# A hardware loop over heads in a grouped convolution: rounds of eight heads in place of two

**Trace summary.** The page is one execution under the profiler, slowest core; times in us unless marked ns, Lnnn a source line. Parts: engine busy times, 40 slices in busy tenths (PEclk is TensorE's granted clock), DMA queues, the critical chain, the costliest instruction groups (busy, mean ns, idle before and its releaser), DMA issues. The chain is left out here.

```text
span 3286.9 us, 73345 instructions
## 1 busy us (share of the span) xinstructions
PE 3042.2 (93%) x28192; PEld 2069.6 (63%) x28192; DVE 1949.9 (59%) x3459; ACT 1397.3 (43%) x2097; POOL 1241.7 (38%) x848
## 2 busy tenths in 40 slices
PE   3999999999999997999999999999977999999999
PEld 1556565665656665878888888788853555545554
DVE  7666665666665553454444444444547788777873
ACT  2636455463636344554554555455512222222220
POOL 4133130414223125544554454455445444444430
PEclk9999999999999998999999999999978999999999
DMA  6585656656484548666665666666433334434331
GB/s 201 167 253 149 197 175 193 186 161 212 138 246 116 192 154 190 156 153 144 158 162 139 141 162 158 142 155 160 101 105 117 111 118 137 132 132 135 110 116 71
DMA packets 310011, 504.93 MB, mean 154 GB/s; under 512 B 20528, under 2 KB 203952, under 8 KB 297392
## 3 DMA queue, kind: packets, MB, share of 16 engines
q1 hardware_dynamic: 309680, 500.09, 54.4%
HBM read 277.06 MB, written 222.95 MB: 152 GB/s over the span
## 5 line engine op out<-in xcount | busy, mean ns | idle before, releaser
L1695 PE MATMUL bank<-o_XQ,o_w 128*128 128x512 f16 x2304 | 517.7, 383 | 4.4 <-POOL o_XQ L1345 4.0
L993 POOL TENSOR_TENSOR c_Xv<-c_Pv,c_Xv 128x1088 f16<-128x1088 f32 x128 | 275.6, 2187 | 576.6 <-ACT c_Xv L1011 576.6
L116 PE MATMUL bank<-c_W5k,c_Xk 128*128 128x128 f16 x2048 | 355.0, 221 | 54.5 <-issue 33.0
L1695 PEld LDWEIGHTS bank<-o_XQ,o_w 128*128 128x128 f16 x2304 | 225.2, 98 | 274.2 <-issue 10.3
L117 PE MATMUL bank<-c_W5k,c_Xk 128*128 128x128 f16 x2048 | 354.8, 221 | 0.0
L118 PE MATMUL bank<-c_W5k,c_Xk 128*128 128x128 f16 x2048 | 354.8, 221 | 0.0
L116 PE MATMUL bank<-c_W5v,c_Xv 128*128 128x128 f16 x2048 | 350.9, 219 | 3.6 <-issue 3.6
L117 PE MATMUL bank<-c_W5v,c_Xv 128*128 128x128 f16 x2048 | 350.9, 219 | 0.0
L118 PE MATMUL bank<-c_W5v,c_Xv 128*128 128x128 f16 x2048 | 350.8, 219 | 0.0
L116 PE MATMUL bank<-d_XH,d_wqh 128*128 128x512 f16 x768 | 294.2, 383 | 30.0 <-DVE d_XL L523 12.3
L117 PE MATMUL bank<-d_XH,d_wql 128*128 128x512 f16 x768 | 294.1, 383 | 0.0
(11 more groups left out here) (179 smaller groups left out, 8147.5 us busy)
## 6 DMA issues: line engine op xcount, KB each, us to landing
grids<-d_G SPq DMA_DIRECT2D x48, 2312.0 KB, 12.0
c_Pk<-grids SPq DMA_DIRECT2D x32, 1156.0 KB, 8.3
c_Pv<-grids SPq DMA_DIRECT2D x32, 1156.0 KB, 13.7
c_Pq<-grids SPq DMA_DIRECT2D x32, 1156.0 KB, 17.6
d_X<-xp SPq DMA_DIRECT2D x32, 1024.0 KB, 13.3
d_XR<-xp SPq DMA_DIRECT2D x64, 512.0 KB, 4.2
x1a<-d_XR SPq DMA_DIRECT2D x64, 512.0 KB, 5.9
qconv<-c_Q SPq DMA_DIRECT2D x256, 128.0 KB, 6.4
```

Source lines behind the costliest of these rows:

```text
L116: nc.tensor.matmul(out, wh, mh, start=start, stop=False)
L993: pool.tensor_tensor(rows_of_blocks(kind, odd, i, 1), grid_rows(kind, odd, i), rows_of_blocks(kind, odd, i, 0), ALU.subtract).then_inc(spl ...
L1695: ins = nc.tensor.matmul(ps(("c", i))[:], w1[:, tap * 2 + kt, mt * 128:(mt + 1) * 128], view(XQ[par], kt * PADW * PADW + (8 * n + tap // 3 ...
```

**Starting point.**

- three timed runs, median: 3295.0 us (3286.52 to 3296.12)
- the profiled execution's own time: 3288.72 us
- its span, first to last instruction: 3286.9 us
- TensorE busy, mean granted clock: 3042.2 us (93%), 0.975
- VectorE, ScalarE, GpSimd busy: 1949.9, 1397.3, 1241.7 us
- instructions in the span: 73345
- instruction queues of the DMA: 260 + 71 packets, 4.26 + 0.58 MB

**Computes.**

```python
# layer 0
qkv = _conv2d(x, w_qkv)                              # 768 channels
agg = _conv2d(qkv, w_dw, groups=3 * td, pad=2)       # 5 x 5, depthwise
agg = _conv2d(agg, w_pw, groups=3 * HEADS)           # 8 -> 8 within a head
ms = jnp.concatenate([qkv, agg], axis=1)
ms = ms.reshape(B, -1, 3 * DIM, H * W).transpose(0, 1, 3, 2)
q, k, v = jnp.split(ms, 3, axis=-1)
q, k = jax.nn.relu(q), jax.nn.relu(k)
v = jnp.pad(v, ((0, 0), (0, 0), (0, 0), (0, 1)), constant_values=1.0)
kv = jnp.einsum('bgnd,bgne->bgde', k, v)
out = jnp.einsum('bgnd,bgde->bgne', q, kv)
out = out[..., :-1] / (out[..., -1:] + EPS)
...
x = x + _conv2d(out, w_proj)
# layer 1
x = x + conv3x3_quantised(_gn(x), weight, bias)
```

**Patch.** In `phase_conv` the loop of every engine goes over rounds of eight heads: three passes of eight heads, and the last eight heads behind the loop, in place of fifteen passes of two heads and the last two. The order of the heads, the buffers, the instructions of a head and the waits between engines are the same.

```diff
     NB, bank, R = K.NB, K.bank, K.R
     PAIRS = NB // 2
+    ROUND = 8
...
         def heads(e, body):
-            with e.Fori(0, HEADS // 2 - 1) as hp:
-                for odd in range(2):
-                    body(e, hp, odd, 2 * hp + odd, True)
-            for odd in range(2):
-                body(e, HEADS // 2 - 1, odd, HEADS - 2 + odd, odd == 0)
+            with e.Fori(0, HEADS // ROUND - 1) as r:
+                for i in range(ROUND):
+                    body(e, r * (ROUND // 2) + i // 2, i % 2, r * ROUND + i, True)
+            for h in range(HEADS - ROUND, HEADS):
+                body(e, h // 2, h % 2, h, h < HEADS - 1)
...
-                with sp.Fori(0, HEADS // 2 - 1) as hp:
-                    for odd in range(2):
-                        body(sp, odd, 2 * hp + odd)
-                body(sp, 0, HEADS - 2, further=False)
-                body(sp, 1, HEADS - 1, following=False, further=False)
+                with sp.Fori(0, HEADS // ROUND - 1) as r:
+                    for i in range(ROUND):
+                        body(sp, i % 2, r * ROUND + i)
+                for h in range(HEADS - ROUND, HEADS):
+                    body(sp, h % 2, h, following=h < HEADS - 1, further=h < HEADS - 2)
```

**Estimate beforehand.** The prediction took TensorE to set the pace in the convolution. From 3295.0 us it took off 33 to 39 us (32.8 us of idling at pass ends, up to 6 us of clock), expecting 3259 us, between 3245 and 3276.

**After the run.** Faster: a run takes 1.5% less time than it did.

The kernel with rounds of eight takes 3244.69 us (median of four runs, 3243.92 to 3246.13) against 3295.56 us for the kernel before (four runs, 3286.52 to 3296.39): ratio 0.9852, 95% interval 0.9835 to 0.9870, so about 50.9 us less. The profiled execution took 3244.9 us, its span is 3243.1 us. That is 43.8 us less than the span before; the profiled execution before was one of the quicker ones of its kernel.

A forecast was written before the change was run, and what follows sets the result against it.

The forecast's parts named there:

- Where the change acts, TensorE sets the pace: Grouped convolution: TensorE is busy all the window at full clock in ordinary stretches; other engines mostly wait.
- Fifteen idle places are fifteen ends of passes, 2.73 us each; twelve go, 32.8 us: TensorE in the convolution: 41.0 us idle without releaser is fourteen jumps back and one exit; three remain, saving 32.8 us.
- If a third of the ends of passes cost 1.5 us of clock, fewer of them give another 6 us at most: TensorE after a pass ends: clock 0.63 for four microseconds loses 1.5 us; twelve fewer ends save at most 6 us.
- The seam might be work that grows with the body: Top of TensorE's loop body: work growing with heads, three times four times 4.4 us, 53 against 41, about 3307 us; slower: 0.04.
- Nothing else changes: Matmuls, transfers and waits otherwise stay as they are; other engines' savings at pass ends lie in slack.

**Why the prediction was right about the jumps and short on the whole.**

The main cause of the measured gain is TensorE's jump back at the end of a loop pass. With rounds of two TensorE takes fourteen such jumps in the grouped convolution, each a branch of 3.3 to 3.9 us in the trace that leaves the array idle for 2.6 us on average; with rounds of eight it takes two. The convolution, from its first to its last k matmul, became 34.2 us shorter (1155.3 to 1121.1). With TensorE's loop alone in rounds of eight the kernel took 3236.3 us against 3284.5 on the same chip; with all other loops in rounds of eight and TensorE's left at two it took 3283.9, no change.

- *Where the change acts, TensorE sets the pace.* Right. The other engines' branches are 40 to 74 ns, and with TensorE's loop alone changed the convolution took 1118.4 us, no more than the 1121.1 with every loop changed.
- *Fifteen idle places are fifteen ends of passes, 2.73 us each; twelve go, 32.8 us.* The sum held, in part by luck, since its errors cancel. The loop is left once, and that branch takes 79 ns with no idling, so there are fourteen jumps. Of the fifteen places two (3.6 and 4.4 us) were the first head waiting for its data. The k matmuls show 33.0 us without a releaser at jumps, and a further one, 3.1 us, was listed under the split grids (21.5 - 18.4): 36.1 us at fourteen jumps, 2.6 each. Two are left, 5.0 us. That is 31.1 us of idling gone, close to the 32.8 forecast. About 2 us more come with it, since the last matmul before a jump lists 0.22 us where a next one would have followed after 0.056: 12 x 0.16.
- *If a third of the ends of passes cost 1.5 us of clock, fewer of them give another 6 us at most.* In the profiled pair this gain did not come. Before, two of the fourteen jumps were followed by a lower granted clock, one near 1336 us and this one (windows, TensorE alone: window, us, PE busy and count, granted clock, DMA share, GB/s):

```profile
1840.00:1844.00 4.00, 4.00 (x45) 0.59 0.30 71
```

  After, both jumps that are left were, 0.70 and 0.60 over four microseconds, so the number stayed at two. With TensorE alone in rounds of eight neither was:

```profile
1517.70:1521.70 4.00, 4.00 (x74) 1.00 0.42 109
1796.90:1800.90 4.00, 4.00 (x73) 1.00 0.46 114
```

  The kernel before, profiled once more on the chip of that run, had four of fourteen. One such stretch, partly at 1.2 GHz in place of 2.4, costs about 1.6 us (4.00 x 0.41), so between these two some 6.6 us were saved, and their convolutions differ by 40.4 us in place of 34.2. In the four profiles with fourteen jumps (the kernel before twice, the one with only the other engines changed, the one with added code) it was two, four, five and six of them, 17 of 56. So the third was near as an average, but the number varied from execution to execution with the same TensorE loop, and that the first pair gained nothing by it is no more than what two executions happened to show.
- *The seam might be work that grows with the body.* It is not: with a body four times as long the branch took 3.8 us, within its former 3.3 to 3.9, and the idle stretch was 2.49 us. With no jump at all (rounds of sixteen) the convolution was another 4.8 us shorter than with TensorE alone in rounds of eight.
- *Nothing else changes.* This step failed, and it is the largest part that a profile shows of the 14 us between the forecast, 3259, and the measured 3244.7, which lies a hair below the forecast's lower end, 3245. The profiles differ by 43.8 us: 34.2 less in the convolution, 11.9 less in the first stage, whose code is the same, and 2.3 more in what follows. The other 7.1 us of the measured 50.9 no profile divides; the profiled execution of the kernel before was quicker than its median. The convolution starts at 1237.1, 1225.0 and 1234.9 us in three kernels with a longer TensorE loop (rounds of eight on all engines, on TensorE alone, rounds of sixteen), and at 1248.1 to 1250.5 us in the profile before, its repetition, the one with only the other engines changed, and the one with added code; but also at 1249.8 us in the one with a short loop added to each head, whose TensorE loop is long as well. Most of the difference goes with TensorE's wait for the residual add, 15.6 to 18.5 us in the slower five and 0.4 to 10.4 in the quicker three; the add itself waits for a load of the residual, 90.2 us in all before, 76.4 after and 60.8 with TensorE alone in rounds of eight. What moves that load is open: neither code added behind the loop nor the other engines' loops do it alone. How much the first stage gains as a rule is less sure than these single profiles make it look, since the one that starts at 1225.0 us was the fastest of its kernel's four executions.

What makes the long jump slow is shown in part. With a small loop of 24 instructions added to each head, TensorE jumped back in at most 0.25 us there, while the big loop's jumps in the same run took 3.4 to 3.8. In the 4.5 us around one big jump of the kernel before, whose branch began at 1404.26 us, the DMA queues moved this (GB/s in 40 slices of 1404 to 1408.5 us, and packets and MB by queue):

```profile
GB/s 18 9 0 0 0 0 0 0 0 0 146 0 0 0 0 0 0 0 0 0 0 0 0 0 0 0 0 0 0 0 0 0 55 173 200 228 310 164 182 155
...
q8 instruction: 2, 0.03, 3.2%
```

About one microsecond into the branch a single burst is fetched (146 GB/s over a slice of 0.11 us is 16 KB, the size of an instruction packet: 0.03 MB for two), and then nothing moves until the matmuls are about to start again at 1407.95. So the wait fits the fetching of code that is not at hand. Between two jumps the fetching goes on: from 1334 to 1404 us, most of one pass over two heads, the same queue moved 8 packets, 0.13 MB, and in the kernel after, which takes no jump in that stretch, 8 as well. So the two-head body seems to be brought in anew on each pass, and only at the jump does TensorE wait. That the branch waits for this packet is argued from the order of times, not shown by a run. At what length of body a jump turns slow was not tried: VectorE's body of eight heads, some 365 instructions in the trace, jumped back in at most 74 ns, and TensorE's of two heads has over 1920.

The Trainium skill, "Advanced Engine Details and Errata", section "Control Flow Timing", gives a compare-and-branch about 108 ns. On TensorE the trace shows less for branches that leave a loop (67 to 83 ns) and about twice the figure for the short jumps (222 to 247 ns); the long jump, 3.3 to 3.9 us, is over thirty times the figure, and the measurement decides. Its section "ISA Cache" tells of lines of 16 KB or 256 instructions. The packets of the queue q8 agree in size (260 packets, 4.26 MB before). By that figure, as an estimate, the two-head body with its 1920 matmuls and weight loads fills 7.5 such lines and the small loop a tenth of one.

**What to carry to other kernels.**

On an engine that is hardly idle otherwise, look at each loop's branch in the trace: here one that jumped back over TensorE's long body cost microseconds, one that left the loop or closed 24 instructions did not. Unroll only that engine's loop, and only until the jumps are few; the loops of engines with slack can stay as they are. And before multiplying an idle total by a count, look at where each idle place is: start-up waits share the same label, and one jump hid under another.

**What the runs showed of the hardware that I had not expected.**

A loop's branch on TensorE took 67 to 83 ns when it fell through and 3.3 to 3.9 us when it went back over two or eight heads, with no growth between the two; on VectorE, ScalarE and GpSimd the same loops' branches stayed at 34 to 74 ns. An idle stretch of 2.1 to 3.1 us at such a jump was followed by a lower granted clock in 17 of 56 cases with rounds of two. An unchanged first stage was 12 to 24 us shorter in single profiles of kernels whose later code had changed, though 5760 more matmuls behind the loop, read in that stage's time, changed nothing there (1250.5 us against 1249.4).
